# Two layer norms' statistics moved between units of a batch's last attention head, with the normalising, the transposes and ScalarE's copy of the output

## The chip, the cores and the metric

The kernel runs on one core of a Trainium2 chip. The metric is the device time of one execution in microseconds. Nothing is computed on the host, and all inputs and outputs are fp32.

## The reference, cut to what matters

```python
def _gn(v, G=32, eps=1e-5): ...            # group norm over (C//G, H, W)

def _L0_conv_ref(x, w_qkv, b_qkv, w_out, b_out, gamma1, beta1, gamma2, beta2):
    b, c, f, t = x.shape                    # 4, 512, 64, 32: 2048 tokens of 512 channels
    h, dh, scale = 8, 64, 64 ** -0.5
    xn = _layernorm(transpose(x, (0, 2, 3, 1)), gamma1, beta1)
    q, k, v = split(xn @ w_qkv + b_qkv, 3)
    attn = softmax(einsum('bhqd,bhkd->bhqk', q, k) * scale)
    o = einsum('bhqk,bhkd->bhqd', attn, v)  # heads side by side: 2048 x 512 again
    o = _layernorm(o, gamma2, beta2)        # over all 512 channels, so over all eight heads
    return transpose((o @ w_out + b_out) + xn, (0, 3, 1, 2))

x = x + _L0_conv_ref(_gn(x), ...)
```

## The kernel before, in words

Four batches are worked one behind another (three turns of a loop and one written out). Inside a batch the eight heads run in pairs; the head that matters here is the second of the last pair, the *last head*. It has `has_next` false: no later head's projections run beside it.

A head is 32 *units*. Queries are taken in four tiles of 512 (t or q = 0 to 3), keys in blocks of 128, two blocks a unit, so 8 units make a query tile. In unit u the engines do this:

- TensorE (`unit`, L1048 on): the scores of unit u (four matmuls of 512 columns, L1045 and L1046, high and low halves of the fp32 values), then P times V of unit u - 2 (four matmuls, L1026 and L1027, `probs_times_v`), then up to two matmuls for the row maxima of a later query tile (L997, `scores_for_max`). In the last head these end with unit 19, because no later tile is left.
- ScalarE (`unit`, L526 on): two exponentials (L544) and one copy of both that rounds to the high half (L548, `ph`). Before the exponentials it waits for `acc_ready` and `pl_ready` of unit u - 2 or later; before the copy, for P times V of unit u - 2.
- GpSimd (L437): the low half, `pl = probs - ph`, one instruction a unit.
- VectorE (`unit`, L810 on): two sums of probabilities into a PSUM bank (L704, L708, or the copy L702 at a tile's start) and, to unit 19, two maxima (L686).

Two units into a query tile (units 2, 10, 18, 26) the previous tile is finished: ScalarE copies the output out of PSUM (`take_output`, L524), TensorE, whose next P times V waits for that copy, *folds* it (L1009, L1010), and VectorE divides by the sum of probabilities (`take_fold`, L717, L722). In the last head `take_fold` writes straight into `ob`, which holds all 512 channels of a token, so the second layer norm can start there. Tile 3 is folded behind the loop.

This layer norm is spread beside the last head's units (`beside_last` on each engine, called at the end of a unit):

- VectorE, `output_stats(b, t, half)`, planned by `OUT_STATS`: two `bn_stats` of 512 (L732) per half, four token blocks per tile t; with half 1 also four aggregates (L738) and the addition of epsilon (L740), then `ve2_ready`. Before: tile 0 in units 12 and 13, tile 1 in 20 and 21, tile 2 in 28 and 29.
- ScalarE, `output_std`, after unit `OUT_STD` = 21: the square roots for tiles 0 and 1 (L556), with a table load before them and one before the next exponential.
- VectorE, `output_norm`, in units 21 (tile 0) and 25 (tile 1): a reciprocal (L746) and four `tensor_scalar` of 512 in place on `ob` (L749), then `on_ready`.
- TensorE, `turn_outputs` (L1108), after units 22 to 29: four 128x128 transposes for each of 2 tiles x 4 channel blocks into one PSUM bank. Number n waits until ScalarE has read number n - 1.
- ScalarE, `output_hi` (L564, L567), before unit u + 1's own work: gamma and beta, then the high half into `xh`. From n = 2 on it waits for `output_lo` of n - 2, since the staging rows `on_st` are two. VectorE, `output_lo` (L756), at the end of unit u + 1: the low half into `xl`.

Behind the loop come P times V of units 30 and 31, the last `take_output`, the square root, normalising and transposes of tiles 2 and 3, and the output projection with the residual (L1124 to L1126, L763, SyncE's loads L333 and stores L401). The order on every engine is written out by hand; each engine runs its queue in order, and semaphores join them.

## Time and profile before

| what | value |
|---|---|
| median of the runs | 3875.73 us (3 runs, 3874.74 to 3877.66) |
| the profiled execution's own time | 3878.4 us |
| its span, first to last instruction | 3876.6 us |
| mean granted TensorE clock | 0.967 of full speed |
| TensorE / VectorE / GpSimd / ScalarE busy | 94% / 83% / 69% / 67% |

The shares are means over the whole kernel. The part that the diff touches is the last head of each of four batches, some 110 us of each 970. Busy shares can't tell there which engine sets the time; the timelines of the engines, laid side by side, can. In a timeline row the first number is the start in us, the second the duration (of several merged instructions from the first's start to the last's end), and brackets give the idle time before it and what ended it. Consecutive matmuls and VectorE instructions overlap in part, so their cost is the distance between starts.

### The profile page before, as it was taken

The page shows a single profiled execution, that of the slowest core. Times are in us where ns is not written, and L with a number is a line of the kernel's source. Part 1 is how long each engine was busy: PE and PEld are TensorE (multiplying, and loading weights), DVE is VectorE, ACT ScalarE, POOL GpSimd, SP SyncE. Part 2 cuts the span into 40 slices and gives each one's busy share as a digit, 9 for nine tenths or more (in the row PEclk, how much of TensorE's full clock was granted, in tenths as well). Part 3 has the DMA queues.
Part 4 walks back from the last instruction along what each step waited for, and adds up shares of the span by engine and source line. Part 5 has one row for each costly group of instructions (what it writes and reads, how often), then busy time and mean ns, then how long its engine had stood idle before and what let it go on. Part 6 is the DMA issues. An engine that isn't in the chain of part 4 may idle for free. (4 is left out here: it accounts for less than half of the span.)

```text
span 3876.6 us, 62339 instructions
## 1 busy us (share of the span) xinstructions
PE 3635.1 (94%) x16432; PEld 2880.3 (74%) x16432; DVE 3223.5 (83%) x5438; ACT 2593.5 (67%) x3802; POOL 2665.0 (69%) x1104
## 2 busy tenths in 40 slices
PE   3999999998899999999889999999988999999988
PEld 1788888876578788887657888887765888888866
DVE  6888888887888888888778888888877888888884
ACT  2577777776367777777636777777753777777773
POOL 5677777785367777777446777777735777777772
PEclk8999999998899999999889999999988999999998
DMA  5221222221422221222142222221223222222122
GB/s 217 63 44 41 50 43 43 44 73 66 132 61 45 49 44 41 43 42 79 68 129 47 45 50 45 50 45 39 74 86 105 48 44 50 44 50 43 39 74 76
DMA packets 326332, 239.48 MB, mean 62 GB/s; under 512 B 225616, under 2 KB 250192, under 8 KB 322896
## 3 DMA queue, kind: packets, MB, share of 16 engines
q1 hardware_dynamic: 325968, 235.29, 23.8%
q8 instruction: 147, 2.41, 0.3%
q14 instruction: 217, 1.78, 0.2%
HBM read 86.02 MB, written 56.62 MB: 37 GB/s over the span
## 5 line engine op out<-in xcount | busy, mean ns | idle before, releaser
L437 POOL TENSOR_TENSOR pl<-probs,ph 128x1024 fp32r<-128x1024 f32 x1024 | 2449.5, 2402 | 864.5 <-ACT ph L548 858.2
L686 DVE TENSOR_REDUCE nm<-ps 128x1 f32<-128x512 f32 x2048 | 1387.8, 684 | 331.1 <-PE ps L997 326.8
L544 ACT ACTIVATE probs<-ps 128x512 f32<-128x512 f32 x2048 | 1109.4, 593 | 408.5 <-PE ps L1046 387.1
L548 ACT ACTIVATE ph<-probs 128x1024 fp32r<-128x1024 f32 x1024 | 1085.9, 1060 | 308.4 <-PE ps L1027 302.1
L1026 PE MATMUL ps<-ph,v_hl 128*128 128x512 f32 x2048 | 826.4, 404 | 39.7 <-ACT ot L524 24.2
L1045 PE MATMUL ps<-q_hh,k_hl 128*128 128x512 f32 x2048 | 815.8, 398 | 4.6 <-ACT probs L544 4.4
L1027 PE MATMUL ps<-pl,v_hl 128*128 128x512 f32 x2048 | 811.6, 396 | 0.0
L1046 PE MATMUL ps<-q_lm,k_h 128*128 128x512 f32 x2048 | 811.4, 396 | 0.0
L997 PE MATMUL ps<-k_hl,q_hh 128*128 128x512 f32 x2048 | 700.5, 416 | 51.7 <-DVE nm L686 27.6
L704 DVE TENSOR_TENSOR ps<-ps,probs 128x512 f32<-128x512 f32 x896 | 619.9, 692 | 34.7 <-ACT probs L544 31.7
L708 DVE TENSOR_TENSOR ps<-ps,probs 128x512 f32<-128x512 f32 x896 | 619.5, 691 | 8.6 <-DVE ps L704 0.5
L997 PEld LDWEIGHTS ps<-k_hl,q_hh 128*128 128x128 f32 x2048 | 379.3, 190 | 221.1 <-DVE nm L686 114.6
L980 PE MATMUL ps<-xh,w_halves 128*128 128x512 f32 x1536 | 504.6, 398 | 27.0 <-DVE xl L872 27.0
L1026 PEld LDWEIGHTS ps<-ph,v_hl 128*128 128x128 f32 x2048 | 392.1, 191 | 172.3 <-POOL pl L437 51.1
L1046 PEld LDWEIGHTS ps<-q_lm,k_h 128*128 128x128 f32 x2048 | 390.1, 190 | 83.5
L1027 PEld LDWEIGHTS ps<-pl,v_hl 128*128 128x128 f32 x2048 | 392.7, 192 | 78.7
L1045 PEld LDWEIGHTS ps<-q_hh,k_hl 128*128 128x128 f32 x2048 | 389.9, 190 | 80.4 <-ACT probs L544 11.0
L980 PEld LDWEIGHTS ps<-xh,w_halves 128*128 128x128 f32 x1536 | 293.2, 193 | 93.5 <-issue 25.8
L980 PE MATMUL ps<-xl,w_halves 128*128 128x512 f32 x768 | 308.1, 401 | 0.0
L1009 PE MATMUL ps<-fold,ot 128*128 128x64 f32 x1024 | 205.0, 282 | 0.0
L1009 PEld LDWEIGHTS ps<-fold,ot 128*128 128x128 f32 x1024 | 168.8, 195 | 10.9
L1010 PE MATMUL ps<-ones,acc 128*128 128x1 f32 x1024 | 174.3, 239 | 0.0
(102 smaller groups left out, 2733.4 us busy)
## 6 DMA issues: line engine op xcount, KB each, us to landing
q_hh<-rs SPq DMA_DIRECT2D x224, 128.0 KB, 2.4
k_hl<-rs SPq DMA_DIRECT2D x224, 128.0 KB, 2.4
xb<-in_x_dram SPq DMA_DIRECT2D x16, 1024.0 KB, 8.3
w_halves<-w_scratch SPq DMA_DIRECT2D x128, 128.0 KB, 2.6
z_scratch<-xb SPq DMA_DIRECT2D x16, 1024.0 KB, 4.5
vt<-z_scratch SPq DMA_DIRECT2D x64, 256.0 KB, 3.0
out_dram<-vt SPq DMA_DIRECT2D x64, 256.0 KB, 3.2
k_h<-rs SPq DMA_DIRECT2D x112, 128.0 KB, 2.4
```

The costliest lines, as they stand in the source:

```text
L437: nc.gpsimd.tensor_tensor(pl[:, u % 2, :], probs[:, u % 2, :], ph[:, u % 2, :], ALU.subtract).then_inc(pl_ready, 1)
L544: e = nc.scalar.activation(probs[:, u % 2, i * W:(i + 1) * W], ps[:, BANK_S[(2 * u + i + 64 * s) % 3], :], ACT.Exp, scale=SCALE).then_inc( ...
L548: nc.scalar.activation(ph[:, u % 2, :], probs[:, u % 2, :], ACT.Copy).then_inc(ph_ready, 1)
L686: nc.vector.tensor_reduce(nm4[:, q % 2, i, kc:kc + 1], ps[:, BANK_MX[n % 2], :], op=ALU.max, axis=AX.X, negate=True).then_inc(mx_free[n % ...
L704: nc.vector.tensor_tensor(total, total, p, ALU.add).then_inc(acc_step, 1)
L708: nc.vector.tensor_tensor(into, total, p, ALU.add).then_inc(acc_ready, 1)
L980: last = nc.tensor.matmul(ps[:, bank, :], a[:, k, :], x[:, k, w], start=(i == 0), stop=(i == len(terms) - 1))
L997: nc.tensor.matmul(ps[:, BANK_MX[n % 2], :], q_hh[s][:, qs:qs + P], k_hl[s][:, kc * W:(kc + 1) * W], start=True, stop=True).then_inc(mx_fu ...
L1026: nc.tensor.matmul(ps[:, BANK_PV, :], v, ph[:, u % 2, i * W:(i + 1) * W], start=(j == 0 and i == 0), stop=False)
L1027: last = nc.tensor.matmul(ps[:, BANK_PV, :], v, pl[:, u % 2, i * W:(i + 1) * W], start=False, stop=(j == UPB - 1 and i == 1))
L1045: nc.tensor.matmul(ps[:, bank, :], k_hl[s][:, k], q_hh[s][:, w], start=True, stop=False)
L1046: nc.tensor.matmul(ps[:, bank, :], k_h1[s][:, k], q_lm[s][:, w], start=False, stop=True).then_inc(s_ready, 1)
```

## The change

Tile 0's statistics go from units 12 and 13 to unit 20, tile 1's to unit 21 whole; the square roots come after unit 22; tile 0 is normalised in unit 22, tile 1 in two halves in 24 and 25; the transposes stand after units 24 to 31. On ScalarE `output_hi` moves into `unit`, behind `take_output`; the last one stands behind the loop, before the last `take_output`, and the last `output_lo` before `output_norm(b, 2)`.

```diff
--- before.py
+++ after.py
@@ -62,11 +62,11 @@
 
 
 LOAD_OB, LOAD_Z = 5, 14
-OUT_STATS = {UPB * t + LAG + 10 + i: (t, i) for t in range(NT - 1) for i in range(2)}
-OUT_STD = 21
 OUT_EARLY = 2
-OUT_NORM = {OUT_STD + NK * t: t for t in range(OUT_EARLY)}
-OUT_TURN = {OUT_STD + 1 + n: divmod(n, NK) for n in range(OUT_EARLY * NK)}
+OUT_STATS = {20: (0, (0, 1)), 21: (1, (0, 1)), 28: (2, (0,)), 29: (2, (1,))}
+OUT_STD = 22
+OUT_NORM = {22: (0, 0, 4), 24: (1, 0, 2), 25: (1, 2, 4)}
+OUT_TURN = {24 + n: divmod(n, NK) for n in range(OUT_EARLY * NK)}
 BANK_TURN = BANK_PROJ
 BANK_OUT = BANK_MX
 BANK_VAR = [6, 7]
@@ -523,11 +523,13 @@
                 act.wait_ge(fold_full, slot.h * NT + q)
                 nc.scalar.activation(ot[:, :], ps[:, BANK_PV, :], ACT.Copy).then_inc(ot_ready, 1)
 
-            def unit(slot, u):
+            def unit(slot, u, b=None):
                 s = slot.odd
 
                 if u in FOLD and not (slot.first and u == LAG):
                     take_output(slot, FOLD[u])
+                if not slot.has_next and u - 1 in OUT_TURN:
+                    output_hi(b, *OUT_TURN[u - 1])
                 t = ended(QK_PROJ, u)
                 if t is not None and slot.has_next:
                     qk_halves_staged(slot, t)
@@ -632,12 +634,11 @@
                     for slot, u in turn(b, p):
                         unit(slot, u)
                 for slot, u in turn(b, HEADS // 2 - 1, last_pair=True):
-                    if not slot.has_next and u - 1 in OUT_TURN:
-                        output_hi(b, *OUT_TURN[u - 1])
-                    unit(slot, u)
+                    unit(slot, u, b)
                     if not slot.has_next:
                         beside_last(b, u)
 
+                output_hi(b, *OUT_TURN[UNITS - 1])
                 take_output(Slot(b + 1, 0, 0), -1)
                 output_std(b, 2)
                 for n in range(2 * NK, NT * NK):
@@ -740,15 +741,17 @@
                 nc.vector.tensor_scalar(rs2[:, 4 * t:4 * t + 4], mv2[:, 4 * t:4 * t + 4, 1], EPS, None,
                                         ALU.add).then_inc(ve2_ready, 1)
 
-            def output_norm(b, t):
+            def output_norm(b, t, first=0, end=4):
                 r = rs2[:, 4 * t:4 * t + 4]
-                dve.wait_ge(std2_ready, b * NT + t + 1)
-                nc.vector.reciprocal(r, r).then_inc(inv2_ready, 1)
-                dve.wait_ge(inv2_ready, b * NT + t + 1)
-                for i in range(4 * t, 4 * t + 4):
+                if first == 0:
+                    dve.wait_ge(std2_ready, b * NT + t + 1)
+                    nc.vector.reciprocal(r, r).then_inc(inv2_ready, 1)
+                    dve.wait_ge(inv2_ready, b * NT + t + 1)
+                for i in range(4 * t + first, 4 * t + end):
                     on = nc.vector.tensor_scalar(ob[:, i, :], ob[:, i, :], mv2[:, i, 0:1], rs2[:, i:i + 1],
                                                  ALU.subtract, ALU.mult)
-                on.then_inc(on_ready, 1)
+                if end == 4:
+                    on.then_inc(on_ready, 1)
 
             def output_lo(b, t, k):
                 n = t * NK + k
@@ -765,9 +768,11 @@
 
             def beside_last(b, u):
                 if u in OUT_STATS:
-                    output_stats(b, *OUT_STATS[u])
+                    t, halves = OUT_STATS[u]
+                    for half in halves:
+                        output_stats(b, t, half)
                 if u in OUT_NORM:
-                    output_norm(b, OUT_NORM[u])
+                    output_norm(b, *OUT_NORM[u])
                 if u - 1 in OUT_TURN:
                     output_lo(b, *OUT_TURN[u - 1])
 
@@ -917,6 +922,7 @@
                     if not slot.has_next:
                         beside_last(b, u)
 
+                output_lo(b, *OUT_TURN[UNITS - 1])
                 output_norm(b, 2)
                 take_fold(b * HEADS + (HEADS - 1), NT - 1, 0, direct=True, bank=BANK_ACC)
                 for half in range(2):
```

## Rows read from the trace of the kernel before

**Rows 1.** The page: busy time, share of the span and instructions, by engine.
```profile
PE 3635.1 (94%) x16432; PEld 2880.3 (74%) x16432; DVE 3223.5 (83%) x5438; ACT 2593.5 (67%) x3802; POOL 2665.0 (69%) x1104
```

**Rows 2.** Timeline of VectorE: start, duration, instruction; folds around each batch's last head.
```profile
847.55 0.18 DVE L717 RECIPROCAL rden<-ps 128x4 f32<-128x4 f32 x1 [1.06 <-PE ps L1010]
871.65 0.18 DVE L717 RECIPROCAL rden<-ps 128x4 f32<-128x4 f32 x1 [1.01 <-PE ps L1010]
900.80 0.18 DVE L717 RECIPROCAL rden<-ps 128x4 f32<-128x4 f32 x1 [1.01 <-PE ps L1010]
...
1828.22 0.18 DVE L717 RECIPROCAL rden<-ps 128x4 f32<-128x4 f32 x1 [1.01 <-PE ps L1010]
1855.88 0.18 DVE L717 RECIPROCAL rden<-ps 128x4 f32<-128x4 f32 x1 [0.87 <-PE ps L1010]
...
3705.68 0.18 DVE L717 RECIPROCAL rden<-ps 128x4 f32<-128x4 f32 x1 [1.00 <-PE ps L1010]
3728.31 0.18 DVE L717 RECIPROCAL rden<-ps 128x4 f32<-128x4 f32 x1 [1.00 <-PE ps L1010]
3757.33 0.18 DVE L717 RECIPROCAL rden<-ps 128x4 f32<-128x4 f32 x1 [1.00 <-PE ps L1010]
```

**Rows 3.** Timeline of VectorE in units 13 and 14 of the last batch's last head.
```profile
3741.23 1.27 DVE L732 BATCH_NORM_STATS2 bn<-ob 128x6 f32<-128x512 f32 x2
...
3742.96 1.04 DVE L740 TENSOR_SCALAR rs<-mv 128x4 f32<-128x4 f32 x1
3743.92 0.69 DVE L704 TENSOR_TENSOR ps<-ps,probs 128x512 f32<-128x512 f32 x1
```

**Rows 4.** Timeline of GpSimd, same head: units 19 to 21; 30 and 31.
```profile
3761.82 7.25 POOL L437 TENSOR_TENSOR pl<-probs,ph 128x1024 fp32r<-128x1024 f32 x3 [2.33 <-ACT ph L548]
...
3806.21 5.12 POOL L437 TENSOR_TENSOR pl<-probs,ph 128x1024 fp32r<-128x1024 f32 x2 [1.02 <-ACT ph L548]
```

**Rows 5.** Timeline of VectorE from unit 20 to behind the loop, same head.
```profile
3764.09 0.70 DVE L708 TENSOR_TENSOR ps<-ps,probs 128x512 f32<-128x512 f32 x1 [0.46 <-DVE ps L704]
...
3769.30 1.91 DVE L749 TENSOR_SCALAR ob<-ob,mv,rs 128x512 f32<-128x512 f32 x4
...
3783.28 4.00 DVE L749 TENSOR_SCALAR ob<-ob,mv,rs 128x512 f32<-128x512 f32 x4
...
3819.68 2.47 DVE L732 BATCH_NORM_STATS2 bn<-ob 128x6 f32<-128x512 f32 x4
...
3822.60 0.17 DVE L740 TENSOR_SCALAR rs<-mv 128x4 f32<-128x4 f32 x1
```

**Rows 6.** Timeline of ScalarE from unit 21 to unit 31, same head.
```profile
3766.64 1.28 ACT L556 ACT_TABLE_LOAD   x1
3769.22 0.21 ACT L556 ACTIVATE rs<-rs 128x4 f32<-128x4 f32 x1 [1.08 <-DVE rs L740]
...
3777.66 1.07 ACT L544 ACTIVATE probs<-ps 128x512 f32<-128x512 f32 x2
...
3781.05 1.07 ACT L544 ACTIVATE probs<-ps 128x512 f32<-128x512 f32 x2
...
3791.41 0.78 ACT L564 ACTIVATE rs<-ps,par 128x512 f32<-128x512 f32 x1 [3.04 <-PE ps L1108]
...
3807.13 1.06 ACT L548 ACTIVATE ph<-probs 128x1024 fp32r<-128x1024 f32 x1
```

**Rows 7.** Timeline of TensorE: P times V of unit 24, issued in unit 26.
```profile
3785.17 0.76 PE L1026 MATMUL ps<-ph,v_hl 128*128 128x512 f32 x1 [2.75 <-ACT ot L524]
```

**Rows 8.** The chain that ended last: start, duration, work.
```profile
3785.93 0.43 PE ps L1027
...
3811.39 0.79 PE ps L1026
```

**Rows 9.** Windows of batch 1: busy times, then granted clock, DMA share, GB/s.
```profile
902.00:906.00 4.00, 4.00 (x19) 3.27 (x19) 3.66 (x6) 2.92 (x5) 1.39 (x2) 1.00 0.00 0
...
927.00:938.00 11.00, 9.65 (x33) 8.41 (x34) 8.06 (x13) 5.67 (x10) 4.25 (x2) 0.54 0.00 0
```

## The prediction, made before the changed kernel was run

> **What bounds the kernel now.** I read the page first: TensorE 94% busy, VectorE 83% [rows 1]. That is a mean over stages, so I went to the timelines of each engine beside the last head and looked for idle time with a releaser. The folds on VectorE mark the query tiles [rows 2]. In batch 1 the last head's first tile-to-tile step takes 871.65 - 847.55 = 24.10 us, the second 900.80 - 871.65 = 29.15. Both are eight units with the same matmuls; the second has tile 0's statistics in it. In the last batch the steps are 22.63 and 29.02; the second step of batch 2 is 27.66; batch 3 repeats batch 1 (its rows are not shown). Up to unit 19 VectorE has four instructions a unit at 0.6 us from start to start, 2.4 us, which is what GpSimd takes too (7.25 us for three, 2.42 each [rows 4]), while ten matmuls at the full clock take about 2.3 (19 issued in 4 us with the end of one unit open [rows 9]). So up to unit 19 VectorE has no room, and from unit 20, where the maxima end, it has 1.2 us free in each unit.
>
> From unit 23 to 30 ScalarE sets the pace: 3781.05 - 3777.66 = 3.39 us from one pair of exponentials to the next [rows 6], of which `output_hi` is 1.33. In unit 26 P times V waits 2.75 us for the copy of the output [rows 7], which stands behind `output_hi`. TensorE then runs at half the clock: 0.43 us a matmul [rows 8], granted clock 0.54 over 11 us of batch 1 [rows 9]. ScalarE pays for that with 3.04 us of idle time before unit 27 [rows 6]. The stretch ends with GpSimd's last low half, at 3806.21 + 5.12 = 3811.33 [rows 4], for which the last P times V waits until 3811.39 [rows 8]. All behind it (last fold, tiles 2 and 3, projection, stores) keeps its order, so what that matmul gains, the batch gains.
>
> **Part 1, units 12 and 13 are relieved.** The second half of tile 0's statistics costs VectorE 3743.92 - 3741.23 = 2.69 us, 1.0 of it an addition of epsilon that takes 1.04 us instead of 0.17, since it ends as GpSimd's instruction does [rows 3, 5]. The first half is two more `bn_stats`, 1.2. Together 3.9 us on the engine that has no room. In batches 1, 3 and 4 more hangs on it: TensorE idles behind VectorE, its clock falls around unit 15, and a second delay follows. Free of both, the step should look like the one ahead of it, 24.1: batch 1 gains 29.15 - 24.10 = 5.0, batch 3 as much, batch 4 29.02 - 24.1 = 4.9, batch 2 27.66 - 24.1 = 3.5. Sum 18.4.
>
> Not all of this is kept. In the last batch the first step took 22.63 and not 24.10, because the clock stayed full behind its fold; elsewhere it fell for some 4 us there. So one such fall costs 24.10 - 22.63 = 1.5 us. Behind the fold of unit 18 it falls in no batch now, behind that of unit 10 in all four. With units 12 to 17 now as dense as 4 to 9, the fold of 18 may come to look like that of 10. I count two falls in four batches, 3.0 us. **Part 1: 18.4 - 3.0 = 15.4 us.** Bounds: 4 x 3.9 - 4 x 1.5 = 9.6, and 18.4.
>
> **Part 2, units 20 to 25.** I lay the new order out in the last batch's times of before (the gain of part 1 comes off at the end).
>
> VectorE ends unit 20's sums at 3764.09 + 0.6 = 3764.7 [rows 5]. Four `bn_stats` with aggregates to the start of the addition take 3822.60 - 3819.68 = 2.92 [rows 5]: 3767.6. There GpSimd is in its third instruction, to 3761.82 + 7.25 = 3769.07 [rows 4]; as in the row of 1.04 us, the addition waits for it: 3769.15. Sums of unit 21 to 3770.35, statistics of tile 1 to 3773.35 (GpSimd is idle by then), sums of unit 22 to 3774.55, reciprocal and four normalisings 0.2 + 1.9 (1.91 us for four where GpSimd is idle [rows 5]) to 3776.6.
>
> ScalarE ended unit 21 at 3766.64 [rows 6], where the table load stood. Now unit 22 comes there, its P times V arrives about 0.3 late, and it ends at 3769.0. Table load 1.3, then the second root waits for tile 1's statistics: 3773.35, done 3773.6, and with the load back (1.3) the exponentials of unit 23 start at 3775.1. The wait for statistics grows from 1.08 us [rows 6] to about 2.8. Queued behind it are the exponentials of unit 23, then GpSimd's low half, and TensorE, which can issue only the first half of unit 24's scores and idles some 5 us. Its clock falls, as it did in the 3 to 4 us before the first transposes. I take about 4 us at half: the second half of the scores and P times V of unit 22, six matmuls at 0.43, end at 3778.3. Unit 24's exponentials run at 3777.3, its high half to 3779.5, first `output_hi` 1.33 to 3780.9, exponentials of unit 25 there; now they stand at 3781.05 [rows 6]. So the late start, the removed `output_hi` before units 23 and 24 and the extra wait nearly cancel: gain 0.15.
>
> **Part 3, unit 26 and the end.** Unit 25's high half ends at 3783.05. `take_output` now comes first, to 3783.6; P times V of unit 24 begins there after 1.1 us of idle time instead of 2.75, at the full clock: 0.9, fold 1.85, transposes to 3786.9. ScalarE meanwhile has `output_hi`, exponentials of 26 at 3784.9, high half to 3787.0, `output_hi` 1.33, exponentials of 27 at 3788.4 with no wait on TensorE (now it waits 3.04 us and they come at 3791.41 + 1.35 = 3792.8 [rows 6]). Four more units at 3.39: unit 31 at 3801.9, high half to 3804.1, low half 2.4 to 3806.5. Before: 3811.33. The `output_hi` of transposes 7 falls behind unit 31, where ScalarE waits for P times V anyway (high half done at 3807.13 + 1.06 [rows 6], P times V of 31 not before 3811.39 [rows 8]); it costs nothing, and if that cover were gone, 1.33. **Gain 4.8 us a batch** if the clock holds. If it falls behind unit 26's fold, unit 27's scores, P times V and transposes go at half, and its high half is about 1.5 late. I take that for two batches of four: 4 x 4.8 - 3 = **16.2 us**. Bounds: 4 x (4.8 - 3.5) = 5 where fold, scores and P times V all go at half, 4 x 6.2 = 25 where the addition of unit 20 does not wait and nothing falls.
>
> At full cover the two halves of tile 1's normalising (units 24, 25) are free: they meet GpSimd's instructions, as the four of now did (4.00 us against 1.91 [rows 5]), but transposes 4 need them only after unit 28, some 6 us later. VectorE is nearly full from there: sums 1.2, `output_lo` 0.6, waiting for GpSimd, and from 28 on statistics. By my layout each `output_lo` is ready 0.3 us before the `output_hi` two units later wants its staging row, the distance in units being that of now. An uncovered delay there is paid by ScalarE at once, up to 1 us a unit. SyncE's and GpSimd's queues are moved past nothing: no DMA is touched.
>
> **Sum.** 15.4 + 16.2 = 31.6 us. Against the profiled execution's own time, 3878.4 - 31.6 = 3846.8; the median of the runs lies 2.7 lower, so I predict 3844.
>
> A rule that speaks against counting on this: the Trainium skill, TensorE: Matmul & The Clock Gate, "What's actually happening", says the monitor behind the gate runs freely and isn't set by the kernel, so where a stall meets it is chance. The trace agrees in kind: equal code fell in three batches around unit 15 and not in the fourth. By that rule every change upstream deals the falls anew.
>
> **The rivals.**
>
> *A. The clock falls at every new opportunity* (behind folds 18 and 26 in all batches). For it: the fall behind unit 10's fold in four of four. Against it: none behind unit 18 now. Part 1 gives 18.4 - 6 = 12.4, part 3 4 x 3.3 = 13: gain 25.5, 3850.
>
> *B. VectorE becomes the bound from unit 24 on.* For it: normalisings and `output_lo` block against GpSimd [rows 5], margin 0.3 us. Against it: nearly the same load per unit now. If it costs 3 to 4 us a batch, parts 2 and 3 give about 4 in all: gain 19, 3857.
>
> *C. Better than forecast*: no falls at all, and unit 20's addition slips through. 18.4 + 4 x 6 = 42: 3834.
>
> *D. Slower: TensorE stays at half the clock from unit 24 to 31.* After 5 us idle instead of 3.4 the clock may not come back: the 11 us at 0.54 of now show how long it can last [rows 9]. At 0.43 a matmul a unit with transposes takes 8 x 0.43 + 0.8 = 4.2 against ScalarE's 3.39, and the fold 1.5 more: 8 x 0.8 + 1.5 = 8, with a second wait of the root for another of GpSimd's instructions (2.4) 10.4 lost against 4.8 + 4.6 gained. It decides once half clock lasts over seven of the eight units. Then 3875.7 + 4 = 3880. Against it: at 2.2 us of matmuls in 3.39 the clock is full today in the same stretch.
>
> *E. Nothing, 3876*: units 12 to 19 are paced by something else and the wait at 26 only moves. Against it: the two steps of rows 2.
>
> **How the numbers follow.** Forecast 0.50, A 0.18, B 0.14, C 0.11, D 0.04, E 0.03. The likeliest one's own range is 3838 to 3849; with C and B's bounds the range is 3829 to 3861. Under 0.2% (8 us) this kernel's runs tell nothing. Faster: forecast, A, B, C, 0.93; same 0.03; slower 0.04.
>
> **What would show it.** In the changed kernel's trace: a step from fold 10 to fold 18 near 24 us shows part 1, 27 or more refutes it. The second root's wait near 2.8 us, the exponentials of unit 23 some 8.5 us behind the end of unit 21's high half, and unit 25's in their old place relative to fold 18 show part 2. P times V of unit 24 idle under 1.5 us, no idle time over 1 us on ScalarE before unit 27, and the last low half 4.8 us earlier relative to fold 18 show part 3. Waits of `output_hi` on `output_lo` over 0.5 us a unit would show B, a granted clock near 0.5 from unit 24 to 31 D. The forecast is wrong most easily by falls of the clock at places where I count none.

## The result, and the profile of the changed kernel

The changed kernel takes 3843.68 us (median of 4 runs, 3842.57 to 3845.16), the kernel before beside it on the same chip 3876.69 (4 runs). The ratio is 0.9914, with a 95% interval of 0.9897 to 0.9932, which lies clear of 1: 33 us less, or 0.86%. The forecast was 3844. Its profiled execution took 3845.16 us, with a span of 3843.3 and a mean granted clock of 0.973 (before: 3878.4, 3876.6 and 0.967). Durations below come from that execution, so the difference that they have to explain is 33.3 us of span.

The page, busy time of each engine, to be held against [rows 1]:

```profile
PE 3613.7 (94%) x16432; PEld 2862.2 (74%) x16432; DVE 3241.8 (84%) x5438; ACT 2595.0 (68%) x3802; POOL 2663.9 (69%) x1104
```

No counts changed. TensorE is busy 21.4 us less though it does the same, and the mean granted clock is higher. VectorE is busy 18.3 us more, because more of its instructions take as long as the GpSimd instruction beside them: the 64 low halves `xl` sum to 11.3 us more, the 64 normalisings of `ob` to 5.2 and the 16 additions of epsilon to 2.9. Nothing on this page says where the time was gained; the folds do. This is VectorE's timeline at those of batches 2 and 4 (start, duration, instruction, idle time before it and its releaser), to be held against [rows 2]:

```profile
1794.79 0.18 DVE L718 RECIPROCAL rden<-ps 128x4 f32<-128x4 f32 x1 [1.07 <-PE ps L1016]
1819.04 0.18 DVE L718 RECIPROCAL rden<-ps 128x4 f32<-128x4 f32 x1 [1.01 <-PE ps L1016]
1841.65 0.18 DVE L718 RECIPROCAL rden<-ps 128x4 f32<-128x4 f32 x1 [1.01 <-PE ps L1016]
...
3702.43 0.18 DVE L718 RECIPROCAL rden<-ps 128x4 f32<-128x4 f32 x1 [1.00 <-PE ps L1016]
3726.66 0.18 DVE L718 RECIPROCAL rden<-ps 128x4 f32<-128x4 f32 x1 [1.00 <-PE ps L1016]
```

The step from the fold of unit 10 to that of unit 18 was 27.66 us in batch 2 and is 1841.65 - 1819.04 = 22.61; in batch 4 it was 29.02 and is 24.23. Read in the same way for all batches, in us:

| batch | fold 10 to 18, before | after | fold 18 to the fold behind the loop, before | after |
|---|---|---|---|---|
| 1 | 29.15 | 24.16 | 61.27 | 55.55 |
| 2 | 27.66 | 22.61 | 61.69 | 56.90 |
| 3 | 29.10 | 22.56 | 61.36 | 56.96 |
| 4 | 29.02 | 24.23 | 61.60 | 58.50 |

The first pair of columns gains 21.4 us, the second 18.0: together 39.4. The span gained only 33.3. The other 6 were lost where no instruction changed, mostly at three places outside these columns: two steps from the fold in unit 26 of the head before the last one to that in unit 2 of the last head (batches 1 and 3) grew from 22.75 to 24.3 us, and the step across the boundary from batch 2 to batch 3 grew by 2.3.

What happens around the roots, in the last batch. VectorE:

```profile
3738.19 1.85 DVE L741 TENSOR_SCALAR rs<-mv 128x4 f32<-128x4 f32 x1
...
3741.35 2.46 DVE L733 BATCH_NORM_STATS2 bn<-ob 128x6 f32<-128x512 f32 x4
...
3744.26 0.17 DVE L741 TENSOR_SCALAR rs<-mv 128x4 f32<-128x4 f32 x1
...
3745.95 1.91 DVE L751 TENSOR_SCALAR ob<-ob,mv,rs 128x512 f32<-128x512 f32 x4
...
3750.98 2.94 DVE L751 TENSOR_SCALAR ob<-ob,mv,rs 128x512 f32<-128x512 f32 x2
```

GpSimd in the same stretch, and its last low half:

```profile
3732.73 9.64 POOL L437 TENSOR_TENSOR pl<-probs,ph 128x1024 fp32r<-128x1024 f32 x4 [3.93 <-ACT ph L550]
3748.24 2.38 POOL L437 TENSOR_TENSOR pl<-probs,ph 128x1024 fp32r<-128x1024 f32 x1 [5.87 <-ACT ph L550]
...
3775.53 2.34 POOL L437 TENSOR_TENSOR pl<-probs,ph 128x1024 fp32r<-128x1024 f32 x1 [1.27 <-PE ps L1033]
```

ScalarE:

```profile
3739.93 1.28 ACT L558 ACT_TABLE_LOAD   x1
3741.22 0.21 ACT L558 ACTIVATE rs<-rs 128x4 f32<-128x4 f32 x1
3744.46 0.21 ACT L558 ACTIVATE rs<-rs 128x4 f32<-128x4 f32 x1 [3.04 <-DVE rs L741]
3744.69 1.28 ACT L546 ACT_TABLE_LOAD   x1
3745.98 1.08 ACT L546 ACTIVATE probs<-ps 128x512 f32<-128x512 f32 x2
...
3751.95 1.07 ACT L546 ACTIVATE probs<-ps 128x512 f32<-128x512 f32 x2
...
3754.02 0.57 ACT L524 ACTIVATE ot<-ps 128x512 f32<-128x512 f32 x1
```

TensorE, the second half of unit 24's scores, P times V of unit 24 and that of unit 31:

```profile
3746.63 0.80 PE L1051 MATMUL ps<-q_hh,k_hl 128*128 128x512 f32 x1 [4.91 <-ACT probs L546]
...
3754.74 0.47 PE L1032 MATMUL ps<-ph,v_hl 128*128 128x512 f32 x1 [0.56 <-ACT ot L524]
...
3777.92 0.50 PE L1032 MATMUL ps<-ph,v_hl 128*128 128x512 f32 x1 [2.40 <-POOL pl L437]
```

The reader is to see one knot in four views. VectorE's addition of epsilon in unit 20, 128x4 elements, takes 1.85 us instead of 0.17, as it ends with GpSimd's third instruction of the four. That delays tile 1's statistics, for which the second root waits 3.04 us on ScalarE. Behind that root stand the exponentials of unit 23, so GpSimd has nothing for 5.87 us and TensorE nothing for 4.91. In GpSimd's hole VectorE does tile 1's statistics and tile 0's normalising unhindered (0.17, and 1.91 for four); a unit later two normalisings beside GpSimd take 2.94. Then the head runs on: P times V of unit 24 waits 0.56 us for the copy of the output, 2.75 before [rows 7].

The clock, by windows of the changed kernel (stretch and its length, busy time and count of PE, PEld, DVE, ACT and POOL, then granted clock, DMA share, GB/s):

```profile
1819.00:1826.00 7.00, 6.26 (x26) 4.75 (x26) 5.79 (x11) 4.18 (x6) 4.36 (x3) 1.00 0.39 139
1842.00:1849.00 7.00, 6.66 (x22) 5.33 (x23) 4.63 (x9) 3.45 (x6) 3.21 (x2) 0.76 0.00 0
3726.70:3733.70 7.00, 6.35 (x21) 5.07 (x22) 4.43 (x8) 3.23 (x5) 3.07 (x2) 0.76 0.01 2
3746.00:3752.00 6.00, 5.37 (x16) 4.34 (x17) 5.65 (x10) 5.41 (x9) 3.59 (x2) 0.54 0.00 0
3752.00:3779.00 27.00, 21.39 (x104) 14.73 (x103) 26.16 (x38) 24.08 (x37) 17.82 (x8) 1.00 0.00 1
```

Behind fold 10 of batch 2 the clock is now full ("fold 10" is short for the fold in unit 10). Behind fold 18 of batches 2 and 4 it is 0.76 over 7 us, so part of the time at 1.2 GHz instead of 2.4. After the idle time of 4.91 us it is 0.54 for 6 us, and from there to the end of the loop full, 27 us long, though ScalarE, and not TensorE, sets the pace there.

One stretch more differs, and the change does not touch it: from the end of the last low half to the fold behind the loop. TensorE has the same work there in both kernels. Before, in batch 4, it runs from 3811.33 [rows 4] to this fold:

```profile
3818.93 0.18 DVE L717 RECIPROCAL rden<-ps 128x4 f32<-128x4 f32 x1 [1.16 <-PE ps L1010]
```

That is 7.60 us, and 7.53 to 7.73 in the three other batches. In the changed kernel, in batches 3 and 4 (the last low half of batch 4 is shown above):

```profile
2835.99 2.35 POOL L437 TENSOR_TENSOR pl<-probs,ph 128x1024 fp32r<-128x1024 f32 x1 [1.22 <-ACT ph L550]
2844.06 0.18 DVE L718 RECIPROCAL rden<-ps 128x4 f32<-128x4 f32 x1
...
3785.16 0.18 DVE L718 RECIPROCAL rden<-ps 128x4 f32<-128x4 f32 x1 [1.56 <-PE ps L1016]
```

It is 5.73 us in batch 3, 5.7 in batches 1 and 2 too, and 7.29 in batch 4. The windows over it, before (batch 4) and after (batches 3 and 4):

```profile
3811.40:3818.90 7.50, 7.50 (x33) 6.33 (x34) 2.09 (x5) 2.09 (x3) 0.00 (x0) 0.73 0.00 0
...
2838.40:2844.00 5.60, 5.60 (x32) 4.85 (x32) 3.17 (x7) 2.09 (x3) 0.00 (x0) 1.00 0.55 197
3777.90:3785.10 7.20, 7.18 (x33) 6.06 (x34) 3.22 (x7) 2.09 (x3) 0.00 (x0) 0.76 0.00 0
```

So of the 18.0 us between fold 18 and the last fold 6.0 were gained behind the last low half, where the clock is lower in all four batches before and in one after. Why it is, the runs don't say.

### The profile page after: what moved, and what is told of

Same layout as the page of the kernel before. It is cut to its first block and busy times, and to the rows that moved or that the text cites. A ratio compares the mean times of both kernels' runs of the same rounds, so it can differ in the third digit from the quotient of the medians.

```text
span 3843.3 us, 62339 instructions
## 1 busy us (share of the span) xinstructions
PE 3613.7 (94%) x16432; PEld 2862.2 (74%) x16432; DVE 3241.8 (84%) x5438; ACT 2595.0 (68%) x3802; POOL 2663.9 (69%) x1104
## 5 line engine op out<-in xcount | busy, mean ns | idle before, releaser
L1003 PE MATMUL ps<-k_hl,q_hh 128*128 128x512 f32 x2048 | 697.8, 415 | 39.4 <-DVE nm L687 14.9
```

Of the source, the lines that this page charges most:

```text
L1003: nc.tensor.matmul(ps[:, BANK_MX[n % 2], :], q_hh[s][:, qs:qs + P], k_hl[s][:, kc * W:(kc + 1) * W], start=True, stop=True).then_inc(mx_fu ...
```

## The experiments

Theory T: the change gains in two places: VectorE is relieved in units 12 and 13, and ScalarE and TensorE lose less around unit 26. Rivals: the moved statistics carry it all, the copy carries it all, or the gain lies in clock falls alone. All kernels below ran in interleaved rounds with the kernel before on their chip. "10 to 18" and "18 to end" are the steps of the table above, for batches 1 to 4. The code cuts leave out what only serves the edit (a loop over halves, a constant tile).

| kernel | median, us | before beside it | ratio, 95% interval |
|---|---|---|---|
| e1_stats_moved | 3878.45 | 3878.0 | 1.0004, 0.9994 to 1.0014 |
| e2_copy_first | 3863.83 | 3878.0 | 0.9963, 0.9949 to 0.9978 |
| e5_moved_and_first | 3867.94 | 3879.23 | 0.9972, 0.996 to 0.9983 |
| e3_copy_last | 3850.6 | 3878.0 | 0.993, 0.9914 to 0.9947 |
| e4_roots_after_23 | 3854.54 | 3878.0 | 0.9938, 0.9922 to 0.9955 |
| e6_no_table_loads | 3859.59 | 3879.23 | 0.9954, 0.9937 to 0.9971 |
| e7_epsilon_in_root | 3834.33 | 3879.23 | 0.9885, 0.9869 to 0.9902 |

The five others are given in their places. Since the clock falls in one trace and not in another, the medians alone do not say what an edit did. The same stretches of the last head, summed over the four batches of each profiled execution, say more (us):

| kernel | fold 18 to the exponentials of unit 25 | from there to the end of the last low half | from there to the last fold |
|---|---|---|---|
| before | 94.6 | 120.9 | 30.5 |
| changed | 99.0 | 104.5 | 24.4 |
| e1 | 118.8 | 116.2 | 30.7 |
| e2 | 95.3 | 106.2 | 30.5 |
| e5 | 120.4 | 108.3 | 31.2 |
| e3 | 98.9 | 109.9 | 29.1 |
| e4 | 107.3 | 107.2 | 29.3 |
| e6 | 111.3 | 105.5 | 26.9 |
| e12 | 97.9 | 105.6 | 31.4 |
| e7 | 91.2 | 102.9 | 29.2 |
| e8 | 91.9 | 107.0 | 30.1 |
| e11 | 95.4 | 103.3 | 31.4 |

The last column follows the clock: 5.7 us a batch where it is full, 7.0 to 8.4 where it is lower for a part. The changed kernel has the least there, no part of its plan accounts for that, and every kernel derived from it (e3, e4 and e6 to e12) shows 2.4 to 7.0 us more.

The third rival falls by equal clocks. Batch 2 of the kernel before has no second fall of the clock between folds 10 and 18, only the one behind fold 10, and takes 27.66 us; e1 below has the same single fall in all batches and takes 24.0. So some 3.7 us a batch are VectorE's relief without any difference in falls.

**e1_stats_moved: the kernel before with the statistics in units 20 and 21 alone.**

```diff
-OUT_STATS = {UPB * t + LAG + 10 + i: (t, i) for t in range(NT - 1) for i in range(2)}
+OUT_STATS = {20: (0, (0, 1)), 21: (1, (0, 1)), 28: (2, (0,)), 29: (2, (1,))}
```

> The kernel before with tile 0's and tile 1's statistics moved to units 20 and 21, and nothing else. My theory: the move is two things at once. It frees VectorE in units 12 and 13, and the step from fold 10 to fold 18 falls to 22.6 to 24.2 us in each batch, 5 us less. But the roots stay behind unit 21 and now wait for both tiles' statistics, which end 4 us later (3773.4 instead of 3769.2 in the last batch's old times), so the exponentials of unit 22 start some 4 us later and the wait for the output's copy in unit 26 is as long as before. Net about 1 us a batch: 3865 to 3876. Rival: the gain is the relief alone, and the rest of the plan (roots, normalising and transposes later) is not needed: 3876.7 - 21 = 3856 or below.

The median did not move. 10 to 18 came to 24.05, 24.00, 23.92 and 23.97 us, so the relief of units 12 and 13 is there in full. 18 to end rose from 61.5 to 66.3, 66.25, 66.8 and 66.4. Where it went, on ScalarE:

```profile
3766.48 0.20 ACT L556 ACTIVATE rs<-rs 128x4 f32<-128x4 f32 x1 [4.19 <-DVE rs L740]
```

and on TensorE:

```profile
3768.53 1.11 PE L1110 MATMUL ps<-ident,ob 128*128 128x128 f32 x4 [7.58 <-DVE ob L749]
```

With the roots still behind unit 21, the second one waits 4.19 us for statistics that have only begun, and the first transposes come too soon for the normalising: TensorE idles 7.58 us. The relief of units 12 and 13 is paid back in full. The first rival falls.

**e2_copy_first: the kernel before with the copy ahead of `output_hi` alone.**

```diff
                 if u in FOLD and not (slot.first and u == LAG):
                     take_output(slot, FOLD[u])
+                if not slot.has_next and u - 1 in OUT_TURN:
+                    output_hi(b, *OUT_TURN[u - 1])
```

> The kernel before with ScalarE's copy of the output ahead of output_hi in unit 26, and nothing else. My theory: P times V of unit 24 starts 1.4 us earlier, TensorE idles about 1.4 us instead of 2.75, its clock stays at 2.4 GHz through the fold, and the exponentials of unit 27 come 3 to 4 us earlier; the fourth transposes then wait for tile 1's normalising. 12 to 16 us in all: 3861 to 3865, with a granted clock near 1.0 where the trace of before shows 0.54. Rival: the idle time only moves (the transposes wait for VectorE's normalising), the clock falls all the same, and at most 1.3 us a batch stay: 3871.

14.2 us faster. 18 to end is 57.6, 58.1, 58.2 and 58.0. P times V of unit 24 waits 1.43 us instead of 2.75 [rows 7]:

```profile
3777.92 0.47 PE L1026 MATMUL ps<-ph,v_hl 128*128 128x512 f32 x1 [1.43 <-ACT ot L524]
```

Its duration of 0.47 is that of the full clock (0.76 before), and the second stall, ScalarE's 3.04 us before unit 27 [rows 6], is 0.98. The copy alone is worth 3.5 us a batch, less than half of the whole (33.0 / 4 = 8.3), and the second column has it: 106.2 against 120.9. The second rival falls.

**e5_moved_and_first: e1 and e2 together.** The diff is the two above.

> The kernel before with both halves of what was tried apart: the statistics in units 20 and 21, and the copy of the output first. Roots, normalising and transposes stay where the kernel before has them (21, 21 and 25, 22 to 29). My theory: the relief of units 12 and 13 is eaten by the late exponentials of unit 22 (the run with the statistics alone gave nothing), and the copy gives its 14 us: 3878 - 14 = 3864. What the changed kernel has beyond that, 20 us, is then the later place of roots and transposes. Rival: the two help each other, since both shorten the same chain in units 22 to 26, and the place of roots and transposes matters little: 3844 to 3852.

11.3 us faster: 10 to 18 at 24.2 us, 18 to end 65.6, 65.6, 63.3 and 65.5. The two effects add up at best: by the medians 13.7 us were to be had. The other 22 us of the change come when the later roots, the normalising behind 22, 24 and 25 and the transposes from 24 on are added; the runs do not split these further. That is one set of moves: the statistics in 20 and 21 give their gain only when what reads them moves too.

**e3_copy_last: the changed kernel with `output_hi` ahead of the copy again.**

```diff
+                if not slot.has_next and u - 1 in OUT_TURN:
+                    output_hi(b, *OUT_TURN[u - 1])
                 if u in FOLD and not (slot.first and u == LAG):
                     take_output(slot, FOLD[u])
-                if not slot.has_next and u - 1 in OUT_TURN:
-                    output_hi(b, *OUT_TURN[u - 1])
```

> The changed kernel with ScalarE's copy of the output behind output_hi again, as it was before the change. My theory: P times V of unit 24 waits about 1.9 us instead of 0.56; that is 1.3 us a batch on the path by itself, and 3 us more where the clock falls behind it: 3849 to 3860. Rival: with the transposes two units later ScalarE is early enough and the order of the two does not matter: 3844 within 3.

3850.6, 6.9 us slower than the changed kernel; 18 to end is 59.9, 59.7, 58.6 and 59.8. P times V of unit 24 waits 1.74 us in the last batch instead of 0.56. The two intervals overlap, so the rows decide: between the exponentials of unit 25 and the last low half it takes 5.4 us more (109.9 against 104.5), 1.3 a batch as expected, and the rest lies where the clock falls. So the copy is worth 5 to 7 us at the new places of the transposes and 14 at the old.

**e4_roots_after_23: the changed kernel with the roots and tile 0's normalising one unit later.**

```diff
-OUT_STD = 22
-OUT_NORM = {22: (0, 0, 4), 24: (1, 0, 2), 25: (1, 2, 4)}
+OUT_STD = 23
+OUT_NORM = {23: (0, 0, 4), 24: (1, 0, 2), 25: (1, 2, 4)}
```

> The changed kernel with the square roots after unit 23 instead of 22 and tile 0's normalising in unit 23 instead of 22; the rest as it is. My theory: the wait of 3.04 us for tile 1's statistics ahead of the second root is covered by unit 23's exponentials and high half (2.07 us), so 1.5 to 2.1 us a batch go: 3835 to 3838. Rival: VectorE is the bound from unit 22 on (its statistics, sums and normalising run without a gap), the exponentials behind the roots are freed but output_hi waits for output_lo, and the time stays: 3842 to 3848.

I expected a gain, as the roots would wait for nothing. It was slower than the changed kernel, by 10.9 us of median, with intervals that overlap a little; 18 to end is 60.6, 60.6, 60.6 and 61.9. VectorE in batch 1:

```profile
905.28 1.87 DVE L741 TENSOR_SCALAR rs<-mv 128x4 f32<-128x4 f32 x1
...
911.31 1.97 DVE L741 TENSOR_SCALAR rs<-mv 128x4 f32<-128x4 f32 x1
```

TensorE there:

```profile
918.23 1.11 PE L1114 MATMUL ps<-ident,ob 128*128 128x128 f32 x4 [7.27 <-DVE ob L751]
```

Without the hole that the wait of the root tears into GpSimd's work, the second addition of epsilon too stands behind GpSimd, 1.97 us, and the normalising comes so late that the transposes leave TensorE idle for 7.27 us. The wait on ScalarE was not the bound: VectorE was.

**e6_no_table_loads: the changed kernel without the table loads around the roots.** The roots of tiles 0 and 1 are replaced by copies, so that these tiles are divided by the variance and the output is not the layer norm's.

```diff
-                nc.scalar.activation(rs2[...], rs2[...], ACT.Sqrt)
+                nc.scalar.activation(rs2[...], rs2[...], ACT.Copy if t < OUT_EARLY else ACT.Sqrt)
```

> The changed kernel with the square roots of tiles 0 and 1 replaced by a copy, which needs no table load, so that of ScalarE's work behind unit 22 only the wait for the statistics stays (these two tiles are then normalised with the variance itself; the computation is changed there). My theory: the first load is covered by the 3.04 us wait for tile 1's statistics, so only the second, 1.28 us a batch, is gained: 3838 to 3840. Rival: ScalarE is the bound of the whole stretch and both loads count, 2.6 us a batch: 3833; or VectorE is, and nothing comes: 3844.

2.6 us less work a batch in the middle of ScalarE's chain, and it was *slower* than the changed kernel by 0.40 points of the ratio, 15.5 us. 18 to end rose to 61.5, 62.4, 59.9 and 60.0, 15.8 us more in sum (243.7 against 227.9). Batch 1, VectorE:

```profile
914.11 6.13 DVE L752 TENSOR_SCALAR ob<-ob,mv,rs 128x512 f32<-128x512 f32 x4
```

GpSimd:

```profile
915.07 2.36 POOL L437 TENSOR_TENSOR pl<-probs,ph 128x1024 fp32r<-128x1024 f32 x1 [4.51 <-ACT ph L550]
917.62 2.34 POOL L437 TENSOR_TENSOR pl<-probs,ph 128x1024 fp32r<-128x1024 f32 x1 [0.20 <-ACT ph L550]
```

ScalarE:

```profile
921.45 0.78 ACT L567 ACTIVATE rs<-ps,par 128x512 f32<-128x512 f32 x1 [3.90 <-PE ps L1115]
```

The exponentials come a table load earlier, so GpSimd starts 0.96 us into the four normalisings. Two are done by then at 0.48 each, and the third and the fourth each wait out one of GpSimd's instructions: 6.13 us instead of 1.91. The transposes and then ScalarE's `output_hi` stand behind them. Of the 15.8 us 12.3 are lost ahead of unit 25, where this happens, and 2.5 behind the last low half.

**e12_delay_for_load: e6 with a delay in place of a load.** If that reading is right, work without any purpose should bring the time back. One copy of 1300 columns into a spare tile stands on ScalarE behind the roots.

```diff
                     for t in range(OUT_EARLY):
                         output_std(b, t)
+                    nc.scalar.activation(spare[:, :], xl[:, 3, 0:1300].bitcast(F32), ACT.Copy)
```

> The run without table loads (3859.6 us), with one copy of 1300 columns on ScalarE where the second table load stood: some 1.2 us of plain delay ahead of the exponentials of unit 23, nobody reads its result (roots still replaced by a copy, computation changed there). My theory: the load helped only by being late. With the delay GpSimd's low half of unit 22 ends, and that of unit 23 begins, as in the changed kernel, tile 0's normalising takes 1.9 us again, the transposes do not wait, and the time returns to 3842 to 3847: a delay that makes the kernel 12 to 17 us faster. Rival: something else of the missing loads costs the time (the variances in place of roots, the first output_hi), and the delay is added or hidden: 3858 to 3864.

3848.9 us (before beside it 3875.42; ratio 0.9921, 0.9904 to 0.9938): 1.3 us of added work a batch made e6 faster, by 10.7 us of median (the intervals of the ratios just touch) and 9 of 18 to end (234.9 against 243.7). VectorE, batch 1, now as in the changed kernel:

```profile
914.59 1.91 DVE L754 TENSOR_SCALAR ob<-ob,mv,rs 128x512 f32<-128x512 f32 x4
```

GpSimd:

```profile
916.61 2.38 POOL L438 TENSOR_TENSOR pl<-probs,ph 128x1024 fp32r<-128x1024 f32 x1 [5.56 <-ACT ph L551]
```

This is the cleanest evidence in the study: the same instructions of VectorE on the same inputs, and only their place against GpSimd shifted. Ahead of unit 25 the delay brought back all that e6 had lost, 13.3 us (97.9 against 111.3, and 99.0 in the changed kernel); one fall of the clock behind fold 18, 1.4 us, is in that. What is still missing against the changed kernel, 7 us of 18 to end, lies behind the last low half (31.4 against 24.4), where the clock is at its lower level for a part in all four batches:

```profile
1895.20:1903.50 8.30, 8.29 (x33) 6.91 (x34) 3.20 (x7) 2.08 (x3) 0.00 (x0) 0.65 0.59 226
```

**e9_no_loads_strided and e10_epsilon_strided: is it the form of the instruction?** The normalising reads and writes its row as 256 pairs with a stride of 256 elements, which was meant to take VectorE out of the form that waits.

```diff
-                    on = nc.vector.tensor_scalar(ob[:, i, :], ob[:, i, :], ...)
+                    o = ob[:, i, :].rearrange("p (a c) -> p c a", a=2)
+                    on = nc.vector.tensor_scalar(o, o, ...)
```

> The run without table loads (roots of tiles 0 and 1 replaced by a copy, computation changed there), which took 3859.6 and not the 3839 I had expected, with one more edit: the four normalisings of each tile read and write ob with a stride of two blocks of 256 instead of straight through. My theory for the 16 us lost there: without the loads GpSimd's low halves of units 22 and 23 run beside VectorE's normalising of tile 0, whose tensor_scalar needs the way to SBUF that GpSimd holds, so four of them took 6.13 us instead of 1.91 and the first transposes came 4 us later. In a form with stride the instruction should run at one element a cycle without taking that way: 0.6 us each whatever GpSimd does, and the time falls to 3833 to 3840. Rival: it was not that, but ScalarE running ahead of the transposes (3.90 us idle before the first output_hi), and the form does nothing: 3855 to 3862.

> Epsilon in ScalarE's square root (3834.3 us) and the strided normalising together. My theory: there the normalising of tile 0 meets no instruction of GpSimd (1.92 us for four), that of tile 1 does (3.04 and 1.96 us for two each) but is needed only six us later, so the stride gives little in the loop and costs 0.1 us an instruction behind it, where tiles 2 and 3 are normalised on the path: 3832 to 3836. Rival: VectorE, which runs without a gap from unit 20 to 31, is the bound, and 2 to 3 us a batch go: 3824 to 3828.

e9 took 3862.53 us (before beside it 3877.48; 0.9962, 0.9948 to 0.9976), e10 3836.13 (0.9894, 0.9877 to 0.991); their parents e6 and e7 had 0.9954 and 0.9885, so neither ratio is better; both are slightly worse, within the intervals. VectorE in e9, batch 1:

```profile
914.73 6.54 DVE L753 TENSOR_SCALAR ob<-ob,mv,rs 128x512 f32<-128x512 f32 x4
```

and the same four in e10, where GpSimd is idle until the last of them ends:

```profile
912.46 2.64 DVE L751 TENSOR_SCALAR ob<-ob,mv,rs 128x512 f32<-128x512 f32 x4
```

Alone, the strided form costs 0.66 us instead of 0.48; beside GpSimd it waits all the same. My theory about the form fell. Which property of the instruction makes it wait stays open.

**e7_epsilon_in_root: no addition of epsilon at all.** ScalarE adds epsilon as the root's bias and reads the variances directly.

```diff
-                nc.vector.tensor_scalar(rs2[...], mv2[..., 1], EPS, None, ALU.add)
...
-                act.wait_ge(ve2_ready, b * NT + t + 1)
-                nc.scalar.activation(rs2[...], rs2[...], ACT.Sqrt)
+                act.wait_ge(mv2_done, b * KB + 4 * t + 4)
+                nc.scalar.activation(rs2[...], mv2[..., 1], ACT.Sqrt, bias=eps[:, :])
```

> The changed kernel with epsilon as the bias of ScalarE's square root (a constant tile) instead of VectorE's addition, for all four tiles. My theory: VectorE is the bound in units 20 to 22, and its addition waits up to 1.87 us there for GpSimd's instruction to end; without it the second root's wait falls from 3.04 to about 1.2 us and the exponentials of unit 23 come 1.8 us earlier: 6 to 8 us in all, 3836 to 3838. Rival: VectorE's next instructions on SBUF alone (the normalising in unit 22) meet GpSimd instead, and little is left: 3842 to 3845.

3834.33 us, the best of all kernels here, with the whole computation done: against 3843.68 it is 9.4 us less, by the ratios to the kernel before 11 (the intervals overlap by 0.0005). ScalarE, batch 1:

```profile
911.70 0.30 ACT L559 ACTIVATE rs<-mv,eps 128x4 f32<-128x4 f32 x1 [0.83 <-DVE mv L741]
```

The second root waits 0.83 us instead of 3.04, and TensorE's idle time before the second half of unit 24's scores falls from 4.91 to 2.85. How much of the gain is due to that must be read with care. In the profiled executions the spans differ by 3843.3 - 3831.7 = 11.6. The four steps of the last head, summed over the batches, are 416.8 us in the changed kernel and 413.3 here: 3.5. Nearly all the rest, 7.9, is at single steps elsewhere: the one across the boundary from batch 1 to 2 is 2.4 shorter than in the kernel before and the one that ends in unit 2 of batch 2's last head is 1.5 shorter, while of the changed kernel's three longer ones only that of batch 1 is left. Whether these belong to the version or are chance, the runs don't say. The 3.5 hide more than they show: from fold 18 to the end of the last low half e7 is 9.4 us shorter (91.2 + 102.9 against 99.0 + 104.5), more than the 6 to 8 of my theory, and falls of the clock behind the last low half and behind fold 10 took 6.2 back.

**e8_epsilon_and_roots_23: e7 with the roots behind unit 23.** Here the roots wait for nothing, and the additions that hurt e4 are gone.

> Epsilon in ScalarE's square root, together with the roots and tile 0's normalising in unit 23 (which alone cost 11 us). My theory: what made the later roots slow was VectorE, 3.8 us late by two waits for GpSimd of 1.87 and 1.97 us; without them ScalarE's wait is covered and the kernel is near the one with epsilon in the root: 3832 to 3840. Rival: the transposes behind unit 24 wait for the normalising anyway (7.27 us in the run before) and the clock falls: 3846 to 3852.

3842.75 us (before 3879.23; 0.9904, 0.9887 to 0.992), between the two expectations. The last heads alone read more clearly than the medians, since the single steps elsewhere drop out. Their four steps sum to 416.8 us in the changed kernel, 430.6 in e4, 413.3 in e7 and 415.9 here. So the later place costs 13.8 us with the additions of epsilon and 2.6 without them. Falls of the clock are in both numbers. From fold 18 to the end of the last low half alone it costs 11 us with the additions (107.3 + 107.2 against 203.5) and 4.8 without (91.9 + 107.0 against 194.1). So more than half of e4's loss there was the additions' wait for GpSimd, as its rows said; the rest goes with the lateness itself. The medians of e7 and e8 differ by more, 8.4 us; the spans differ by 10.0, and 7.8 of that is at steps outside the last heads.

**e11_filler_matmuls: the changed kernel with 20 matmuls into an unused bank while TensorE waits ahead of unit 24's second half.**

```diff
+                    if not slot.has_next and (u, i) == (24, 1):
+                        pe.wait_ge(mx_free[1], slot.mx_half + steps_before(slot, 20))
+                        for _ in range(20):
+                            nc.tensor.matmul(ps[:, BANK_MX[1], :], ...)
```

> The changed kernel with 20 matmuls of 512 columns into an unused PSUM bank, in the 4.9 us in which TensorE waits for the exponentials of unit 23; their result is never read. They take 4.6 us at the full clock and fit in the wait. My theory: the clock then does not fall there, but ScalarE pays only 0.53 us for the fall today, so 0.5 us a batch at most: 3841 to 3844. Rival: the fall behind that wait also sets the later ones (behind the fold of unit 26, at the end of the loop, behind it), and keeping it away gives 1.5 us or more a batch: 3838 or less. If the filler runs past the wait at the lower clock, it costs: 3845 or more.

3841.45 us (before beside it 3877.48; 0.9904, 0.9888 to 0.9921), 2.2 below the changed kernel with intervals that overlap. TensorE in batch 1:

```profile
914.34 0.50 PE L1055 MATMUL ps<-q_hh,k_hl 128*128 128x512 f32 x1 [0.30 <-ACT probs L546]
```

The idle time is filled and the matmul runs at the full clock (0.50 instead of 0.80), as meant. 18 to end came to 56.3, 58.8, 56.3 and 58.9 against 55.55, 56.90, 56.96 and 58.50, and the last heads sum to 417.1 us, 416.8 without the filler. But that is two effects of opposite sign. Batch 1 has no fall behind fold 18 in either kernel. There the exponentials of unit 25 come 0.48 us earlier, and from them to the last low half it is 0.40 less: 0.9 us a batch, more than my 0.5. Behind the last low half 7.0 us were lost (31.4 against 24.4), since the clock now falls there in all four batches. So the clock fall behind the roots' wait is worth little to remove, and that little was taken back by falls elsewhere; whether the filler brought these on, one trace can't say.

## Why the prediction was right, and where it was not

**Part 1, size off.** The mechanism holds: e1 shows it alone. Forecast for the step from fold 10 to fold 18 were 18.4 us, measured 21.4. In batches 2 and 3 the fall behind fold 10 disappeared, so these steps came to 22.6 and not 24.1 (gains of 5.05 and 6.54 instead of 3.5 and 5.0). Behind fold 18 the clock fell in three batches, 2, 3 and 4, where I counted two: 4.4 us up to the exponentials of unit 25 instead of 3.0.

**Part 2, right to a few tenths.** All times are in the last batch and shifted by the difference of the two folds of unit 18, 3757.33 - 3726.66 = 30.67. The addition of unit 20 waits for GpSimd: predicted 3769.15, measured 3738.19 + 1.85 + 30.67 = 3770.7. The second root waits 3.04 us (about 2.8 predicted), the exponentials of unit 23 start 3745.98 - 3737.53 = 8.45 us behind the end of unit 21's high half (8.5), TensorE idles 4.91 (some 5). Everything stands 1.5 us later than laid out, exponentials of 23 at 3776.65 instead of 3775.1 and those of 25 at 3782.6 instead of 3780.9, which is the fall behind fold 18 that part 1 had priced and this walk had not. In batch 1, where it did not fall, the exponentials of unit 25 stand 23.64 us behind fold 18, and 23.52 before: the old place, as laid out.

**Part 3, mechanism right, the sum by luck.** From the exponentials of unit 25 to the end of the last low half it is 3775.53 + 2.34 - 3751.95 = 25.92 us; before it was 3811.33 - 3781.05 = 30.28. Gain 4.36 with 4.8 predicted. P times V of unit 24 waits 0.56 us with 1.1 predicted, and ScalarE's 3.04 us before unit 27 are gone. In batches 1 to 3 the same stretch went from 30.2 to 26.2, so the four gave 16.4 us with 16.2 predicted. But the 16.2 were 4 x 4.8 less 3.0 for two falls behind fold 26, and no such fall came. A gain too high by 0.7 us a batch and two falls that did not come made up for each other.

**The term that was missing.** I wrote that all behind the last low half keeps its order, so that it gains nothing of its own. It gained 6.0 us, 30.5 to 24.4, with the same instructions and another clock: in three batches it no longer falls there.

**The sum, right with help.** From fold 10 to the last fold the gain was 21.4 - 4.4 + 16.4 + 6.0 = 39.4 us, 8 more than the 31.6 of the forecast. Against it stand 5.4 us lost at three steps whose instructions did not change, which no term of the sum had, and 0.6 in small pieces. The first of the three, in batch 1, even lies ahead of the first instruction that differs between the kernels, so no edit brought it about. It took 24.3 us in the changed kernel and in ten of the twelve experiments, so it is the kernel before whose one trace was lucky there. Two misses of opposite sign brought the total within 2 us. The step that failed is the treatment of clock falls: I counted them at two folds and took them as fixed elsewhere. The Trainium skill, TensorE: Matmul & The Clock Gate, "What's actually happening", was the warning that the prediction cited and then left out of its sum. These runs agree with it: in each of the twelve experiments three to five steps outside the last heads differ from the kernel before by 0.7 to 2.8 us, in both directions.

**The rivals.** A asked for falls behind folds 18 and 26 in all batches: fold 18 has three, fold 26 none. B did not come true in the changed kernel but stood close: e4 and e6 are near to B, brought on by shifts of one unit and of 1.3 us, at 14 and 17 us in the last heads (430.6 and 433.4 against 416.8), of which 4.9 and 2.5 lie behind the last low half and go with the clock. I had given it 14% with a margin of 0.3 us in the wrong place, `output_lo`; the margin that matters is at tile 0's normalising, 0.4 us: it ends at 3747.86 and GpSimd starts at 3748.24. C is out: the addition of unit 20 waited in all four batches (1.85 to 1.87 us), and e7, which takes it away, ran in 3834.33, where C stood, with falls of the clock left. D is out: the lower clock goes after some 6 us. E is out by the first pair of columns.

## What to carry to other kernels

Ask of each VectorE instruction of a kind that waits where it meets GpSimd's long ones: here a `tensor_scalar` of four columns cost 0.17 or 1.85 us, and four normalisings 1.9 or 6.1, by place alone. A wait elsewhere can be what keeps them apart, so removing it, or work ahead of it, may cost more than it gives, and moves of producers and readers have to be judged together: alone they gave 0 and 14 us of 33. Where the clock falls in some batches and not in others, leave several us of range for falls at places that the change does not touch, and compare stretches with the same falls before calling a difference an effect.

## What the runs showed of the hardware

**Some VectorE instructions wait whole GpSimd instructions.** A `tensor_scalar` of 4 elements a partition took 1.64 to 1.97 us beside GpSimd in the changed kernel, e1, e4 and e6, and 0.17 without it. The low half `xl`, with both inputs in SBUF, took up to 2.3 us beside it and 0.69 alone. `bn_stats` of 512 elements and the sums with one input in PSUM took the same beside it as alone (2.46 us for four, 0.70). So did a reciprocal of 4 elements a partition in SBUF, here in e4 within an instruction of GpSimd:

```profile
919.42 0.17 DVE L748 RECIPROCAL rs<-rs 128x4 f32<-128x4 f32 x1
...
918.31 2.38 POOL L437 TENSOR_TENSOR pl<-probs,ph 128x1024 fp32r<-128x1024 f32 x1 [5.06 <-ACT ph L550]
```

The Trainium skill, SBUF — State Buffer, "SBUF: two separate sides", describes the port pair that both engines share as an exclusive lock: whoever starts first has it for the whole instruction. The 6.13 us of e6 agree, two instructions at 0.48 and two that wait out one of GpSimd's each. The page ties VectorE's side of it to a two-port mode or two SBUF inputs. The second kind agrees with the low halves. The strided form of e9, slower at 0.66 us, waited as well, 6.54 us for four; no run here shows in which mode it ran.

**Falls of the clock move.** A fall behind a fold costs 1.5 us (24.1 against 22.6 for the same step), one at a batch's boundary 2.4. From the last low half to the last fold it is 5.7 us at a granted clock of 1.00, 7.3 at 0.76 and 8.3 at 0.65 (over the stretch; changed kernel and e12). Taking time out of one head moved them in others, unchanged in code: in the changed kernel three steps outside the last heads grew and the fall behind fold 10 went away in batches 2 and 3. The step ahead of unit 2 of the last head in batch 1, ahead of every changed instruction, took 22.75 us in the kernel before and 24.3 in the changed one and in ten of the twelve experiments. So one profiled execution of each kernel is not enough to say which of these belong to a kernel; that stays open.
